# The front of an early-fusion kernel in one list of calls per engine, with some of its work moved off VectorE

## The edit

The rounds of the front are gone. Every engine has one list that names each call of the front and of the first attention sequences (0 to 8) in its own order; the loop follows as before. Besides:

- The sum and the squares of a patch tile are made by ScalarE (two activations with an accumulator) instead of `bn_stats` and `bn_aggr` on VectorE. ScalarE multiplies the gain into the patch weights, in 6 chunks; VectorE subtracts the mean in 2 halves.
- GpSimd makes the block scales of the FFN weights, for batches of 2, 3 and 3 pieces, and the low part of the qkv weights. VectorE takes one reciprocal per batch instead of one per piece.
- The transposed FFN weights go through one PSUM bank (`bank_b`) instead of two; all down pieces come first, then gate and up.
- Small inputs are joined on the host into fewer loads, the patch weights come in two loads, and the loads have another order.
- The zero rows of `h2_dram` are stored from `h2`.
- Several waits move from the first attention calls to the calls that need them.

```diff
 # SyncE
             patch_tile(0)
-            for g, dst in ((g1, gb1[:, 0, :]), (b1, gb1[:, 1, :])):
-            sp.dma_start(wp_raw[:], wp.rearrange("(k p) n -> p k n", p=P)).then_inc(k["wp_loaded"], 16)
-            sp.dma_start(wf[:, NJ * D:NW].rearrange("p (r n) -> p r n", r=KD),
+            sp.dma_start(columns[:], cols).then_inc(k["columns_loaded"], 16)
+            for n in range(2):
+                c = slice(n * KP // 2, (n + 1) * KP // 2)
+                sp.dma_start(wp_raw[:, c, :], wp.rearrange("(k p) n -> p k n", p=P)[:, c, :]).then_inc(wp_loaded[n], 16)
             patch_tile(1)
...
 # VectorE
-            def gain_weights():
-                dve.tensor_tensor(wp_sb[:], wp_raw[:], spread(gb1[:, 0, :], D), ALU.mult).then_inc(k["wp_gained"], 1)
-            def patch_sums(i):
-                dve.wait_ge(px_loaded[i], 16)
-                for n in range(2):
-                    dve.bn_stats(st1[:, 6 * n:6 * n + 6], px[:, i, n * PD // 2:(n + 1) * PD // 2]).then_inc(k["patch_stats"], 1)
             def variances(i):
-                if i + 1 < PT:
-                    dve.wait_ge(k["patch_stats"], 3 * (i + 1) + 2)
-                    dve.bn_aggr(means[i % 2][:, 0, :], st1[:]).then_inc(k["patch_stats"], 1)
...
             def w_maxima(n):
-                dve.tensor_scalar(wshort[:, b], wamax[:, b], SHORT / 6.0, MIN_SCALE, ALU.mult,
-                                  ALU.max).then_inc(k["w_short"], 1)
-                dve.tensor_scalar(wscale[:, b], wamax[:, b], -1.0 / 6.0, -MIN_SCALE,
-                                  ALU.mult, ALU.min).then_inc(k["w_scale"], 1)
+            def w_inverse(i):
+                b = batch_blocks(i)
+                dve.wait_ge(k["w_short"], i + 1)
                 dve.reciprocal(winv[:, b], wshort[:, b]).then_inc(k["w_inv"], 1)
-            def attn_low(c):
-                dve.tensor_tensor(wqkv_lo[:, c, :], wqkv_raw[:, c, :], wqkv_hi[:, c, :].bitcast(F32),
-                                  ALU.subtract).then_inc(k["attn_low"], 1)
 # ScalarE
+            def gain_weights(c):
+                act.activation(wp_sb[:, c, :], wp_raw[:, c, :], ACT.Copy, scale=columns[:, c:c + 1]).then_inc(k["wp_gained"], 1)
+            def patch_mean(i):
+                act.wait_ge(px_loaded[i], 16)
+                after(act, k["patch_stats"], 2 * i)
+                act.activation(px_used[:], px[:, i, :], ACT.Copy, scale=-PD ** -1.5,
+                               accum_out=px_shift[:]).then_inc(k["patch_stats"], 1)
+            def patch_square(i):
+                act.wait_ge(k["patch_stats"], 2 * i + 1)
+                after(act, k["variances"], i - 1)
+                act.activation(px_used[:], px[:, i, :], ACT.Square, bias=px_shift[:], scale=PD ** -0.5,
+                               accum_out=means[(i - 1) % 2][:, 0, 1:2]).then_inc(k["patch_stats"], 1)
 # GpSimd
+            def w_scales(i):
+                b = batch_blocks(i)
+                pool.wait_ge(k["w_amax"], BATCHES[i][-1] + 1)
+                pool.tensor_scalar(wshort[:, b], wamax[:, b], SHORT / 6.0, MIN_SCALE, ALU.mult,
+                                  ALU.max).then_inc(k["w_short"], 1)
+                pool.tensor_scalar(wscale[:, b], wamax[:, b], -1.0 / 6.0, -MIN_SCALE,
+                                  ALU.mult, ALU.min).then_inc(k["w_scale"], 1)
+            def qkv_low(c):
+                pool.wait_ge(k["qkv_high"], c + 1)
+                pool.tensor_tensor(wqkv_lo[:, c, :], wqkv_raw[:, c, :], wqkv_hi[:, c, :].bitcast(F32),
+                                  ALU.subtract).then_inc(k["qkv_low"], 1)
 # TensorE
             def masks(s, odd):
-                if isinstance(s, int) and s == 0:
-                    pe.wait_ge(k["w_low"], len(groups))
-                    pe.wait_ge(k["token_biased"], PT)
-                    pe.wait_ge(k["patch_copied"], 2 * PT)
...
             def first_columns(s):
                 if isinstance(s, int) and s == 0:
+                    pe.wait_ge(k["w_low"], len(groups))
...
+        def tensor_prologue(pe, p, a):
+            p.patch_transposes(0); p.patch_transposes(1); p.average_weights(0); p.bias_product(0); p.project(0)
...
+            pe.wait_ge(k["patch_copied"], 17); pe.wait_ge(k["patch_copied"], 18); pe.wait_ge(k["token_biased"], 7)
+            a.masks(0, 0); a.scores(0, 0); a.transposes(4, 0); a.qk_transposes(1, 1); pe.wait_ge(m["exp_made"], 1)
+            p.project(7); a.pv(0, 0); a.qk(3, 1); a.pv_transposes(0, 0); pe.wait_ge(k["token_biased"], 8)
...
+            p.w_transposes(7); a.project(2, 0); a.qk(7, 1); pe.wait_ge(k["w_low"], 8); p.w_transposes(8)
+            pe.wait_ge(k["w_low"], 9)
+        def vector_prologue(dve, p, a):
+            p.variances(-1); p.centre_weights(0); p.newton_step(-1); p.centre_weights(1); p.w_maxima(0)
+            p.w_maxima(1); p.add_bias(0); p.w_inverse(0); p.token_bias(0); p.token_sums(0); p.variances(0)
+            p.lambda_dots(0); p.newton_step(0); p.token_apply(0); p.w_maxima(2); p.w_maxima(3); p.w_maxima(4)
...
-            for i in range(-1, PT - 5):
-                front(i)
-            for b in range(FIRST, LOOP[0]):
-                if b < 2:
-                    front(PT - 1 + b)
-                steps(b, b % 2)
+            prologue(engine, front, stages)
             with engine.Fori(LOOP[0], LOOP[1] - 1, step=2) as b:
```

More of the change, by code:

```diff
@@ L111, in pass_wait, with early_fusion @@
     engine.sem_inc(passed, 1)
-def early_fusion(nc, patches, txt, wp, bp, g1, b1, g2, b2, wqk_t, wv, basis, wproj_t, lambdas, wgu, wdown,
-                 cos_sin, out):
+def early_fusion(nc, patches, txt, wp, cols, bias_rows, wqk_t, wv, basis, wproj_t, lambdas, wgu, wdown, out):
     h_dram = nc.dram_tensor("h_dram", (NPATCH, D), F32).ap()
@@ L262, in early_fusion @@
                  "wqkv_averaged wqkv_centred wproj_turned "
-                 "attn_high attn_low w_amax w_short w_scale w_inv w_quot w_abs w_sum w_code w_deq w_transposed "
+                 "qkv_high qkv_low wproj_high wproj_low w_amax w_short w_scale w_inv w_quot w_abs w_sum w_code w_deq w_transposed "
                  "w_high w_low pads_zeroed")
         k = {n: sem("t_" + n) for n in names.split()}
+        wp_loaded = [sem(f"t_wp_loaded{i}") for i in range(2)]
         px_loaded = [sem(f"t_px_loaded{i}") for i in range(PT)]
@@ L316, in early_fusion, with batch_of, batch_blocks @@
                 dsts.append((wd_hi[0:w, kk, :], wd_lo[0:w, kk, :], (kk - c) * D, D, w))
-            down.append((srcs, dsts))
+            down.append((KD - 1, srcs, dsts))
         for j in range(0, NJ, 2):
             n = min(2, NJ - j)
+            dst = (slice(0, P), slice(0, KD), slice(j * P, (j + n) * P))
+            gate_up.append((len(pieces), [(jj * D + c * P, P) for c in range(KD) for jj in range(j, j + n)],
+                            [(wgu_hi[dst], wgu_lo[dst], 0, KD * n * P, P)]))
             pieces.append(slice(j * D, (j + n) * D))
[L321 to L339, removed]
+        groups = down + gate_up
+        BATCHES = [(0, 1), (2, 3, 4), (5, 6, 7)]
+        def batch_of(n):
+            return next(i for i, b in enumerate(BATCHES) if n in b)
         def piece_blocks(n):
             return slice(pieces[n].start // BLK, pieces[n].stop // BLK)
+        def batch_blocks(i):
+            return slice(pieces[BATCHES[i][0]].start // BLK, pieces[BATCHES[i][-1]].stop // BLK)
         def psum_as(ap, hi):
             return ap.rearrange("p (k n) -> p k n", k=KD) if len(hi.shape) == 3 else ap
[L348 to L357, removed]
         def front_sync(sp):
@@ L382, in front_sync, with store_tokens @@
             sp.dma_start(wqkv_raw[:, :, 0:2 * D], wqk_t.rearrange("(k p) n -> p k n", p=P)).then_inc(k["qkv_loaded"], 16)
+            patch_tile(2)
+            sp.dma_start(wf[:, NJ * D:NW].rearrange("p (r n) -> p r n", r=KD),
+                         wdown.rearrange("(r p) n -> p r n", p=P)).then_inc(k["wdown_loaded"], 16)
             sp.dma_start(wproj_raw[:], wproj_t.rearrange("(k p) n -> p k n", p=P)).then_inc(k["qkv_loaded"], 16)
+            sp.dma_start(lq[:], lambdas.partition_broadcast(P)).then_inc(k["lambdas_loaded"], 16)
             patch_tile(3)
-            for i in range(4, PT):
+            patch_tile(4)
+            sp.dma_start(wf[:, 0:NJ * D].rearrange("p (j n) -> p j n", j=NJ),
+                         wgu.rearrange("(j p) n -> p j n", p=P)).then_inc(k["wgu_loaded"], 16)
+            for i in range(5, PT):
                 patch_tile(i)
             sp.wait_ge(k["zero_set"], 1)
[L388 to L395, removed]
+            sp.dma_start(h2_dram[ROWS:FT * P, :], h2[0:FT * P - ROWS, :]).then_inc(k["pad_stored"], 16)
+            def store_tokens(i):
+                sp.wait_ge(k["token_ready"], i + 1)
+                sp.dma_start(h_dram[i * P:(i + 1) * P, :], y4[i % 2][:]).then_inc(token_stored[i % 2], 16)
+            return namedtuple("FrontSync", "store_tokens")(store_tokens)
         def front_vector(dve):
@@ L494, in w_codes @@
```

(164 more changed lines are left out.)

234 lines of the change are left out of this document (118 added, 116 removed).

## What the kernel has to compute

```python
h = layernorm_affine(patches(x))          # 32 images, 36 patches of 768 values each
h = layernorm_affine(h @ Wp + bp)         # 1152 image tokens of 256
h = concat([h, txt], axis=1)              # 32 sequences of 36 + 77 = 113 tokens
# differential attention: 16 q/k heads of 16, rmsnorm, rotary, causal, two maps per head
q, k, v = ln(h) @ Wq.T, ln(h) @ Wk.T, ln(h) @ Wv.T
attn = softmax(q1 k1) - lam * softmax(q2 k2)
h = h + (layernorm(attn @ v) * (1 - LAMBDA_INIT)) @ Wproj.T
# FFN, inputs and weights rounded to FP4 with one scale per 16 values
h = h + fp4_linear(silu(fp4_linear(ln(h), w_gate)) * fp4_linear(ln(h), w_up), w_down)
```

## Baseline

| | before |
|---|---|
| median of 3 runs | 550.25 us (549.67 to 553.76) |
| profiled execution, its time and its span | 553.06 us, 551.3 us |
| busy over the span | PE 495.3 (90%), DVE 488.3 (89%), ACT 311.4 (56%), POOL 267.3 (48%) |
| chain that ended last | PE 74%, DVE 16%, issue 4%, ACT 3% |
| largest PE group of the FFN | `bank<-wgu_hi,fx_hi`, x174, 66.4 us |
| ACT copy of half a patch tile, 128x384 | `p_t<-bank`, mean 486 ns |

### Profiler output for the unedited kernel

One profiled execution on the slowest core, in us unless ns is written; L12 is line 12 of the kernel. 1 busy time (PEld: TensorE's weight loads), 2 busy tenths in 40 slices (PEclk: granted clock), 3 DMA queues, 4 the chain that ended last, 5 costly groups with the idle time before them and its releaser, 6 DMA issues.

```text
span 551.3 us, 13752 instructions
## 1 busy us (share of the span) xinstructions
PE 495.3 (90%) x3628; PEld 405.4 (74%) x3628; DVE 488.3 (89%) x1317; ACT 311.4 (56%) x709; POOL 267.3 (48%) x357
## 2 busy tenths in 40 slices
PE   5676666899999999999999978899999999999985
PEld 4564544677777777777777666799888888888974
DVE  5898976788999999999999798989999999999972
ACT  2234223677777777777777866845455544444421
POOL 3354444545444445554444534655555555555540
PEclk9989878899999999999999998999999999999998
DMA  8830001011111111111111120022111121121111
GB/s 196 302 114 27 18 20 32 24 31 49 52 51 51 51 51 51 51 51 51 49 46 55 43 64 27 28 67 57 50 55 57 57 57 57 57 57 51 45 40 42
DMA packets 34156, 32.13 MB, mean 58 GB/s; under 512 B 6130, under 2 KB 32466, under 8 KB 34130
## 3 DMA queue, kind: packets, MB, share of 16 engines
q1 hardware_dynamic: 34130, 31.82, 19.9%
HBM read 23.09 MB, written 8.71 MB: 58 GB/s over the span
## 4 chain that ended last, share of the span: by engine, by line
PE 74%; DVE 16%; issue 4%; ACT 3%; DMA 1%; POOL 0%; SPq 0%; DVEq 0%; ACTq 0%; POOLq 0%
PE bank L153 31%; PE bank_a L153 16%; PE bank L821 5%; PE bank L833 5%; PE bank L812 4%; PE bank L1466 3%; PE bank L846 2%; PE bank_b L862 2%; PE bank_a L777 2%; DVE st L440 1%; DMA wp_raw<-in_wp 1%; PE bank_b L1474 1%; DVE wf L487 1%; PE bank_a L781 1%; PE bank_b L667 1%
## 5 line engine op out<-in xcount | busy, mean ns | idle before, releaser
L907 ACT ACTIVATE pt<-bank 113x452 f32<-113x452 f32 x128 | 60.2, 553 | 42.9 <-PE bank L821 42.9
L1321 POOL TENSOR_TENSOR h_deq<-fh,fhb 128x704 f32<-128x704 f32 x29 | 40.3, 1391 | 68.1 <-DVE fhb L1192 65.6
L153 PE MATMUL bank<-wgu_hi,fx_hi 128*128 128x512 f32 x174 | 66.4, 382 | 2.3 <-DVE fx_lo L1245 2.3
L153 PE MATMUL bank<-wgu_hi,fx_lo 128*128 128x512 f32 x174 | 66.0, 379 | 0.0
L153 PE MATMUL bank<-wgu_lo,fx_hi 128*128 128x512 f32 x174 | 65.9, 379 | 0.0
L977 POOL TENSOR_TENSOR rope<-rope,trig 113x256 f32<-113x256 f32 x64 | 49.2, 788 | 22.8 <-DVE rope L1015 22.8
L984 POOL TENSOR_TENSOR rope<-rope 113x512 f32<-113x512 f32 x32 | 41.0, 1282 | 31.4 <-DVE rope L1021 30.9
L153 PE MATMUL bank_a<-wd_hi,fh_hi 128*128 128x256 f32 x174 | 53.6, 308 | 2.3 <-DVE res L1199 2.3
L153 PE MATMUL bank<-wqkv_hi,xo_hi 128*113 128x512 f32 (+1 forms) x128 | 48.0, 375 | 4.7 <-DVE rope L1015 3.4
L153 PE MATMUL bank_a<-wd_lo,fh_hi 128*128 128x256 f32 x174 | 50.6, 291 | 0.0
L153 PE MATMUL bank_a<-wd_hi,fh_lo 128*128 128x256 f32 x174 | 50.6, 291 | 0.0
(11 more groups left out here) (179 smaller groups left out, 1499.1 us busy)
## 6 DMA issues: line engine op xcount, KB each, us to landing
xb<-h_dram SPq DMA_DIRECT2D x29, 129.0 KB, 2.1
rb<-h_dram SPq DMA_DIRECT2D x29, 128.0 KB, 2.1
h_dram<-h SPq DMA_DIRECT2D x32, 112.9 KB
out<-res SPq DMA_DIRECT2D x28, 128.0 KB, 1.7
px<-in_patches SPq DMA_DIRECT2D x9, 384.0 KB, 8.7
hx<-in_txt SPq DMA_DIRECT2D x32, 77.0 KB
hr<-in_txt SPq DMA_DIRECT2D x32, 77.0 KB
wf<-in_wgu SPq DMA_DIRECT2D x1, 1408.0 KB, 7.4
```

Source lines behind the costliest of these rows:

```text
L153: last = pe.matmul(dst, a(k), w(k), start=(start and n == 0), stop=(n == len(passes) - 1))
L907: act.activation(pt[0:T, r, :, :].rearrange("p s t -> p (s t)"), sc_ps[r][0:T, :], ACT.Exp, scale=1.0 / math.sqrt(HD)).then_inc(m["exp_mad ...
L1321: pool.tensor_tensor(blocks(h_deq[:, 0:INTER], BLK), blocks(h_code[:], BLK), spread(h_scale[:], BLK), ALU.mult).then_inc(f["h_deq"], 1)
```

## Forecast, written ahead of the run

The prediction took VectorE and the fixed rounds of front and attention calls as the bound. With TensorE's floor of about 103 us plus waits, the loop starts at 115 us, 23 us earlier: 550 - 23 = 527 us, range 518 to 539.

## On the chip

Run time went down by 3.0%.

The changed kernel takes 536.0 us (median of 4 runs, 534.3 to 536.9) against 552.0 us before (median of 4), a ratio of 0.970 with a 95% interval of 0.964 to 0.977. The profiled execution took 535.4 us, its span is 533.7 us, against 551.3 us.

A forecast was written before the change was run, and what follows sets the result against it.

The forecast's parts named there:

- What bounds the front: Front up to the attention loop: bound by VectorE, busy 41.2 of 44 us from 16 to 60 us, and by fixed rounds.
- the rounds in which calls follow each other: Front and attention calls in fixed rounds: from 60 to 95 us neither VectorE nor TensorE is full, clock 0.80.
- some 19 us less work for VectorE: Up to 135 us: moved work and batched reciprocals take some 19 of VectorE's 109.4 us, 90 remain.
- 23 us: Start of the attention loop: put at 115 us, 23 us earlier than 138.4, taken as the whole gain.
- The work taken off VectorE: Patch sums 9.1 us, aggregation 1.7, weight gain 1.8, qkv low half 1.8, scale operations 1.5 for each of a pair.
- The reciprocals in batches: Block scales on VectorE: batched reciprocals were to save about 1.5 us more.
- Attention among the patch tiles fills the stretch from 60 to 95 us: From 60 to 95 us: attention starting while patches are still projected fills a stretch where neither engine was full.
- The start of the loop: Masks of the seventh sequence: forecast at 115 us with waits, before at 138.4 us.
- a floor of 103 by TensorE's work: Loop start: TensorE has 87 us of work left from 20 us on, so not before about 103 us.
- 12 us of waits: Between the TensorE floor of about 103 us and the loop start put at 115 us; no source itemised.
- Nothing behind the loop's start changes: Loop and all behind it keep their order, so the gain is what the loop's start moves.
- The other side: Fixed lists stall engines at queue heads, clock stays 0.8, loop some 5 us later: 555 us; slower by over 1% 0.04.

## Afterwards

### Why the prediction was right in size and wrong in a part of its reason

The prediction was 527 us in a range of 518 to 539, and faster by over 1% with a chance of 0.92. The measured 536.0 us lies inside it, 9 us above the 527. All of the change was forecast as an earlier start of the attention loop (the masks of the seventh sequence), which before stood at 138.4 us.

- **What bounds the front.** The prediction named two bounds, VectorE's work and the rounds in which calls follow each other. It priced only the first, as some 19 us less work for VectorE, and never said how much of its 23 us comes from which. The bound by VectorE's work is the step that failed. With the rounds kept and the patch sums and the gain moved to ScalarE (10.8 us of VectorE's work) the kernel took 555.3 us against 553.4 us of before, and 558.2 us against 552.6 us when the sums were put at the end of ScalarE's round. With the new order and all the work back on VectorE it took 538.8 us, 2.7% below before, of the 3.0% that the whole change brings (536.0 us). **The main cause of the gain is the order of the calls**: one list per engine with attention started earlier among the patch tiles, together with the few merged calls and loads that come with it, which no run took apart from it. It gets 80.7 us of VectorE's work and 70.4 us of TensorE's done between 16 and 100 us, where the rounds got 72.4 and 54.2. A VectorE that is busy for 94% of a stretch (41.2 of 44 us) looked like a bound, and with the sums taken out of it (6.0 us of that stretch) the loop started at 144.0 us instead of 138.4. A lower granted clock made TensorE's work up to there 5.9 us longer in that run (101.1 to 107.0 us); without those the loop would, by estimate, start at 138.1 us, so the work that was taken away would still have gained next to nothing.
- **The work taken off VectorE.** The forecast was 19 us up to the start of the attention loop; it was 16.0 (112.3 to 96.3). The reciprocals in batches saved 0.8 us of the 1.5 that were put in. Of what went, some came back in calls that grew: the normalising of the tokens rose from 413 to 756 ns a call, 3.1 us in all. In the new order the patch sums and the gain are worth 5.9 us at the start of the loop (125.4 to 119.4 us) and some 2 us of the time (538.1 to 536.0 us, with ranges that overlap), although they are 11.7 us of VectorE's work. With the block scales and low halves on VectorE in both kernels the same step is 538.8 to 536.2 us, with ranges that do not overlap. Part of the reason is the first 40 us, where the changed VectorE has 23.1 us of work and 16.9 us idle, so work put back there is cheap. The block scales and low halves on GpSimd are worth nothing: with them back on VectorE the kernel took 536.2 us.
- **Attention among the patch tiles fills the stretch from 60 to 95 us.** This held: TensorE 21.7 to 31.9 us, VectorE 27.9 to 33.8 us, granted clock 0.80 to 1.00. The masks of the first sequence, which stood at 94.6 us, stand at 63.6 us, and at 66.9 us in the new order with all the work back on VectorE.
- **The start of the loop.** The forecast was 115 us, a floor of 103 by TensorE's work and 12 us of waits, for which it named no row; it was 119.4. From 20 us on TensorE has 83.3 us of work up to there, which makes the floor 103.3, so the floor was right and the waits, 16 us, were put too low. That they came out this near is luck in part, as nothing was added up for them. The last of them are at the seam: in the step from the sixth to the seventh sequence, 11.7 us instead of 7.0, the last weight pieces go through one bank and TensorE waits 2.5 us for VectorE to empty it. A run with two banks was not made.
- **Nothing behind the loop's start changes.** Nearly: the loop and the transition took 181.5 us instead of 181.6. The FFN took 232.7 us instead of 231.3 in one profile each. The runs between them gave 229.9 to 232.3 us with the same code, so those 1.4 us are not laid to the change.
- **The other side.** The forecast's way to a slower kernel had the lists stall each engine at the head of its queue at a clock of 0.8 and end at 555 us. The lists did not do that. The old rounds with the work moved came out there, at 555.3 and 558.2 us, with granted clocks of 0.72 to 0.88 from 16 to 95 us.

What stays open: which part of the new lists brings the most (the earlier attention, the weight pieces spread behind it, the merged loads, the batches, or the better granted clock). These were not taken apart. Nor was moving the work in the old rounds tried at other places than the two, or with cheaper sums on ScalarE (2.2 us a tile there, 1.3 us on VectorE).

### What to carry to other kernels

An engine that is busy for 94% of a stretch need not be its bound: where several engines hand one round to each other in a fixed order, work taken off the busiest can turn into its idle time, here all of 10.8 us. What it is worth depends on the order: 2 to 3 us in the new lists, nothing in the rounds. Change the order first and measure it alone, then ask again what each engine's load is worth. And count what a call moved to GpSimd does to the calls left on VectorE, when both read and write SBUF, the on-chip memory.

### What the runs showed that was not expected

**With less work on VectorE the rounds were slower, by 0.4 and 1.1%.** In the old rounds with the sums on ScalarE the granted clock from 60 to 95 us was 0.72 instead of 0.80, and from 16 to 60 us 0.88 instead of 0.96 (the sums at the end of ScalarE's round). TensorE's busy time there was 23.0 and 28.6 us, against 21.7 and 29.5 before, for fewer products (82 and 133 instead of 89 and 152). The patch products took 485 ns each up to 100 us, against 422 ns before the change and 384 ns after it (up to 125 us). The full engine clock is 2.4 GHz and the lower level 1.2; the slower kernel's granted clock says that it had more of the lower one. Up to the start of the loop TensorE was busy for 107.0 us instead of 101.1 with the same work, and the loop started 5.6 us later. That the clock alone made the loss is argued and was not isolated.

**A VectorE call that stretches to the end of a GpSimd call.** VectorE's timeline in the changed kernel:

```profile
21.70 0.41 DVE L404 TENSOR_SCALAR y<-y,means,t 128x256 f32<-128x256 f32 x1
...
35.82 1.46 DVE L404 TENSOR_SCALAR y<-y,means,t 128x256 f32<-128x256 f32 x1
```

and GpSimd's:

```profile
35.30 1.83 POOL L625 TENSOR_TENSOR wqkv_lo<-wqkv_raw,wqkv_hi 128x768 fp32r<-128x768 f32 x1
```

The same call took 0.41 us alone and 1.46 us when it started inside the GpSimd call, and then ended at 37.3 us, 0.15 us after it. With the low halves on VectorE the second of these calls took 0.40 us. The Trainium skill, "SBUF — State Buffer", section "Who interferes with whom", says that a pair of ports to SBUF is shared by VectorE and GpSimd, that whoever issues first gets it for the whole instruction while the other is blocked, and that `tensor_scalar` is among the VectorE calls that can take it; this pair of rows agrees. With the low halves and scales back on VectorE the mean of this call was 639 ns instead of 756, which gives back 1.1 us over nine calls.
